# Planes and gate/up weights loaded in 2 KB pieces per partition instead of 4 KB

## The chip, the cores and the metric

The kernel runs on one core of a Trainium2 chip. The metric is the device time of one execution in microseconds (us), the median of several runs. Three runs of the kernel before gave 403.56, 402.25 and 403.62 us, a median of 403.56 us.

## The reference

The input is x, 16 x 256 tokens of 128 features in f32. A layer norm, an attention with low-rank corrections of its weights, and a second layer norm come first; then a mixture of 16 experts:

```python
scores = softmax(flat_x @ gate_w.T).T
topk_weight, topk_idx = top_k(scores, C)          # C = 512 tokens for each of 16 experts
xg = flat_x[topk_idx]
h  = gelu(xg @ Wg.T) * (xg @ Wu.T)                # 128 -> 512 -> 128
eo = (h @ Wd.T) * topk_weight[..., None]
flat_out = zeros.at[topk_idx].add(eo)             # one token can be with several experts
out = flat_out + shared_ffn(hidden_states)
```

The result is normalised and added to the tokens.

## The kernel before, in words

**Stages.** The attention takes the first 105 us or so, the search for each expert's 512 tokens and the shared FFN run up to about 170 us, then come the 16 experts, and last a sum and a layer norm. The change touches the expert stage, and two loads near the start.

**The expert stage.** GpSimd (POOL) issues the indirect transfers. gather(n) (L616 to L626) fetches the 512 tokens of expert n from the table in HBM in four indirect DMAs of 128 rows, L624. scatter(n) (L628 to L648) writes the expert's 512 output rows into a plane in HBM in four indirect DMAs, L644. POOL's order is written out: gather(0) to gather(3), then for each n gather(n + 4) and scatter(n) (L654 to L659). TensorE turns the tokens (L931), multiplies them by the gate and up weights, split into two f16 parts (L937 to L939), and by the down weights (L961). ScalarE computes the GELU and makes the high part of the weights (L1141); VectorE makes the low part (L1501), the product (L1535), and the scaled output eo (L1526).

**Planes.** Two experts share a plane of 4096 x 128 f32 (2 MB): experts 0 and 1 plane 0, and so on to experts 10 and 11; then 12 and 14 share plane 6, and 13 and 15 plane 7. The first expert of a plane writes its rows plainly, the second adds to what is there; before it does, POOL waits until the first one's rows have landed (L637):

```python
if not opens(n):
    w = written_before(n)
    pool.wait_ge(scattered[w % OB], 16 * NS * (w // OB + 1))
```

When both experts of a plane have landed, SyncE (SP) loads it back to SBUF in four transfers of 512 KB (load_plane, L444), eight token rows per partition each, that is 4 KB in one run; VectorE adds each such quarter to the sum (add_plane, L1481, with the addition in L1487). Planes 0 to 6 go this way. Plane 7 is loaded by four other transfers (L472) when scatter(15) has landed, and TensorE adds it (L1002); these are not changed. L995 puts the sum so far into the PSUM banks.

**SP's order.** SP first issues the loads of x (L398), then gate/up weights of experts 0 and 1 (L400, 512 KB each, 4 KB per partition) and their down weights (L402). In the expert stage it goes through e = 2 to 16: it waits until the two f16 parts of expert e - 2 are made, issues the gate/up weights of expert e (L457), waits for the product of expert e - 3 and issues the down weights of e - 1 (L460), and loads a plane if one is due at this e. All of SP's transfers share one DMA queue, q1; POOL's indirect ones use q0. The 16 DMA engines serve both.

**Waits on the changed transfers.** Each transfer adds 16 to its semaphore when it is complete. weights_hi (L1136) waits on gu_loaded, add_plane on plane_loaded, one semaphore for each quarter of a buffer.

Of the kernel before, what the change touches and what calls it, by code (L numbers as in the profile page):

```python
# [19 lines left out]
def pipeline(eng, body, steps, lo, hi, turn=2):  # L20


    for n in range(lo):
        body(n // turn, n % turn)
    with eng.Fori(lo // turn, hi // turn) as h:
        for k in range(turn):
            body(h, k)
    for n in range(hi, steps):
        body(n // turn, n % turn)


def stage(h, k, behind, count, turn=2):

    n = turn * h + k - behind
    if isinstance(n, int) and not 0 <= n < count:
        return None
    return n, h + (k - behind) // turn, (k - behind) % turn


def need(eng, semaphore, value):

    if not isinstance(value, int) or value > 0:
        eng.wait_ge(semaphore, value)


def build(nc, x, low_rank_in, attn_w_in, ffn_w_in, w_experts, out):
# [9 lines left out]
    GU = 2 * IC * P  # L58
# [36 lines left out]
    def closing(m):  # L95
        return SHARES[m][-1]

    with ExitStack() as ctx:
        def sb(name, shape, dt=F32):
            return ctx.enter_context(nc.sbuf_tensor(name, shape, dt))  # L100

        def sem(name):
            return ctx.enter_context(nc.semaphore(name))
# [135 lines left out]
        arrived = [xT[:, :].rearrange("p (t d) -> p t d", d=D),  # L239
                   early[:, :, :].rearrange("p c n -> p (c n)").rearrange("p (t d) -> p t d", d=D)]  # L240


        w_gu = sb("w_gu", [P, 2, GU])
# [81 lines left out]
        plane_loaded = [[sem(f"plane_loaded{i}_{seg}") for seg in range(4)] for i in range(2)]  # L325
# [7 lines left out]
        gu_loaded = [sem(f"gu_loaded{i}") for i in range(2)]  # L333
# [45 lines left out]
        planes_v = [a.rearrange("(q t) d -> q t d", q=P) for a in planes]  # L379
# [12 lines left out]
        @block.sync  # L392
        def _(sp):

            for g in range(NG):
                if g >= 4:
                    sp.wait_ge(x_loaded[g % 4], 16 * (g // 4))
                sp.dma_start(x_sb[:, 4 * g:4 * g + 4, :], x_v[:, 4 * g:4 * g + 4, :]).then_inc(x_loaded[g % 4], 16)  # L398
            for e in range(2):
                sp.dma_start(w_gu[:, e, :], w_experts[e, :, 0:GU]).then_inc(gu_loaded[e], 16)  # L400
            for e in range(2):
                sp.dma_start(w_down[:, e, :], w_experts[e, :, GU:]).then_inc(down_loaded[e], 16)  # L402

            def load_now(n, k):

                need(sp, vals_done, n - 1)
                sp.dma_start(xT_now[:, k, :], xT[:, ds(256 * n, 256)]).then_inc(xT_now_loaded[k], 16)

            def body(h, k):
                if s := stage(h, k, -1, B):  # L410
                    load_now(s[0], s[2])
                if s := stage(h, k, 4, B):

                    n, _, kk = s
                    sp.wait_ge(xr_ready, n + 1)
                    sp.dma_start(table_v[:, ds(2 * n, 2), 0:D], xr[:, kk, :, :]).then_inc(xr_stored[kk], 16)
                if s := stage(h, k, 5, B):

                    n, _, kk = s
                    sp.wait_ge(xrT_ready, n + 1)  # L420
                    sp.dma_start(xT[:, ds(256 * n, 256)], xrT[:, kk, :]).then_inc(xrT_kept[kk], 16)

            def zero(m, lo, hi):

                rows = planes[m].rearrange("(q r) d -> q (r d)", q=P).rearrange("q (b n) -> q b n", n=1024)
                sp.dma_start(rows[:, lo:hi, :], zeros.unsqueeze(1).to_broadcast([P, hi - lo, 1024])).then_inc(zeroed, 16)

            sp.wait_ge(xT_ready, NG)
            load_now(0, 0)
            pipeline(sp, body, A_STEPS, A_LO, A_HI)  # L430


            for p in range(2):
                sp.wait_ge(soft_dve[p], 5)
            sp.dma_start(table_v[:, :, D:ROW], score[:, :, :]).then_inc(score_stored, 16)
            sp.wait_ge(score_stored, 16)
            sp.dma_start(chunked[:, :, :],
                         table.rearrange("(p j) r -> p j r", j=32)[:, :, D:ROW]).then_inc(chunks_loaded, 16)
            sp.wait_ge(zeros_set, 1)
            for m in range(NPL):  # L440
                for b in range(2):
                    zero(m, 2 * b, 2 * b + 2)

            def load_plane(m):  # L444

                n, k = closing(m), m % 2
                sp.wait_ge(scattered[n % OB], 16 * NS * (n // OB + 1))
                need(sp, plane_added, 4 * (m - 1))
                for seg in range(4):
                    t = slice(8 * seg, 8 * seg + 8)  # L450
                    sp.dma_start(arrived[k][:, t, :], planes_v[m][:, t, :]).then_inc(plane_loaded[k][seg], 16)

            for e in range(2, E + 1):
                if e < E:
                    sp.wait_ge(gu_hi_ready, e - 1)
                    sp.wait_ge(gu_lo_ready, e - 1)
                    sp.dma_start(w_gu[:, e % 2, :], w_experts[e, :, 0:GU]).then_inc(gu_loaded[e % 2], 16)  # L457
                if e > 2:
                    sp.wait_ge(eo_done, e - 2)
                    sp.dma_start(w_down[:, (e - 1) % 2, :], w_experts[e - 1, :, GU:]).then_inc(down_loaded[(e - 1) % 2], 16)  # L460

                for m in range(NPL - 1):
                    if e == closing(m) + 6:
                        load_plane(m)
            for m in range(NPL - 1):
                if closing(m) + 6 > E:
                    load_plane(m)

            sp.wait_ge(scattered[(E - 1) % OB], 16 * NS * (E // OB))
            sp.wait_ge(plane_added, 4 * (NPL - 2))  # L470
            for i, (lo, hi) in enumerate(LAST_LOADS):
                sp.dma_start(arrived[(NPL - 1) % 2][:, lo:hi, :], planes_v[NPL - 1][:, lo:hi, :]).then_inc(sum_loaded[i], 16)  # L472
            for g in range(NG):
                on_dve = sum(p < 2 * g + 2 for p in ON_DVE)
                sp.wait_ge(fin_ready_pool, 2 * g + 2 - on_dve)
                need(sp, fin_ready_dve, on_dve)
                sp.dma_start(out_v[:, 4 * g:4 * g + 4, :], x_sb[:, 4 * g:4 * g + 4, :]).then_inc(stored, 16)
            sp.wait_ge(stored, 16 * NG)
# [3 lines left out]
        def _(pool):  # L482
# [79 lines left out]
            def body(h, k):  # L562
                if s := stage(h, k, 1, B):
                    n, _, kk = s
                    pool.wait_ge(exp_done, 2 * n + 2)
                    need(pool, f_var, n - 1)
                    pool.sem_inc(pool_waited, 1)
                    for j in range(2):
                        nc.gpsimd.tensor_scalar(eps_psum2[:, kk, j:j + 1], psums[:, kk, j:j + 1], psums[:, kk, j:j + 1], EPS,
                                                ALU.mult, ALU.mult).then_inc(psums_squared, 1)  # L570
# [438 lines left out]
        def _(act):  # L1009
# [126 lines left out]
            def weights_hi(n):  # L1136

                k = n % 2
                act.wait_ge(gu_loaded[k], 16 * (n // 2 + 1))
                need(act, up_done, IC * (n - 1))  # L1140
                nc.scalar.activation(w_gu_hi[:, k, :], w_gu[:, k, :], ACT.Copy, scale=W_UP).then_inc(gu_hi_ready, 1)  # L1141

# [5 lines left out]
            def gelus(n, c):  # L1148
# [3 lines left out]
                                     scale=1.0 / W_UP).then_inc(gelu_done, 1)  # L1152

            weights_hi(0)

            act.wait_ge(rank_pe, 3)
# [4 lines left out]
            for n in range(E):  # L1161
                gelus(n, 0)
                if n + 1 < E:
                    weights_hi(n + 1)
                gelus(n, 1)
                if n + 1 < E:
                    tokens_hi(n + 1)
                gelus(n, 2)
                gelus(n, 3)
# [10 lines left out]
        def _(dve):  # L1180
# [300 lines left out]
            def add_plane(m, seg):  # L1481

                t = slice(8 * seg, 8 * seg + 8)
                dve.wait_ge(plane_loaded[m % 2][seg], 16 * (m // 2 + 1))
                if m >= 1:
                    dve.wait_ge(plane_added, 4 * (m - 1) + seg + 1)
                nc.vector.tensor_tensor(hsum[:, t, :], hsum[:, t, :], arrived[m % 2][:, t, :],  # L1487
                                        ALU.add).then_inc(plane_added, 1)
# [95 lines left out]
            for m in range(NPL - 1):  # L1584
                if closing(m) + ADD_AFTER > E:
                    for seg in range(4):
                        add_plane(m, seg)
# [90 lines left out]
```

## Time and profile before

| | |
|---|---|
| runs shown, us | 403.56, 402.25, 403.62 (median 403.56) |
| profiled execution, us | 403.5 |
| its span, us | 401.3 |
| POOL busy | 265.0 us, 66% of the span, 316 instructions |
| TensorE matmul busy | 313.0 us, 78% |
| VectorE busy | 253.8 us, 63% |
| DMA queue q1 (SP) | 39200 packets, 57.16 MB |
| DMA queue q0 (POOL) | 7680 packets, 8.92 MB |

The profiled execution took 403.5 us; its span from first to last record is 401.3 us, so 2.2 us lie around it. Busy shares are over the whole span and mix stages with different limits. The issue of a DMA on SP is listed by its start and length; "landing" is the time from the issue to the completion. Indirect DMAs occupy POOL while it issues them, and count as its busy time.

### The profile page before, as it was taken

To read this page: it belongs to the slowest core of one execution; us is meant where nothing else is said; L and a number is where in the kernel's file an instruction comes from. 1 tells how busy PE (TensorE), PEld (TensorE's weight loads), DVE (VectorE), ACT (ScalarE), POOL (GpSimd) and SP (SyncE) were. 2 spreads that over 40 slices of the span, in tenths; PEclk is the share of its full clock that TensorE was granted. 3 is DMA by queue.
4 is the path that set the end of the run, shared out by engine and by line. 5 is a ranking of instruction groups with operands and counts; after the bars stand their busy time and mean duration, and the time that the engine had idled before them with its cause. 6 is when DMAs were issued, how large, how long until landed. Compare 5 with 4: busy or idle time off the path is not lost.

```text
span 401.3 us, 6449 instructions
## 1 busy us (share of the span) xinstructions
PE 313.0 (78%) x1843; PEld 218.1 (54%) x1843; DVE 253.8 (63%) x743; ACT 168.0 (42%) x416; POOL 265.0 (66%) x316
## 2 busy tenths in 40 slices
PE   3979699995679998289999998866996789815820
PEld 1967588884535665156666775543664546602300
DVE  5844376665786667656667666762884657574573
ACT  2743577763347786034344443321442232100163
POOL 4436687878333344277787787687878788785274
PEclk9998999997589999589999999995999969976975
DMA  8600023332489996044545596856658464728524
GB/s 238 215 28 27 27 86 102 118 105 79 89 226 400 403 405 272 7 113 148 155 132 127 181 276 181 278 152 236 119 186 265 107 228 60 256 26 239 205 78 131
DMA packets 47277, 67.29 MB, mean 168 GB/s; under 512 B 12624, under 2 KB 33104, under 8 KB 47248
## 3 DMA queue, kind: packets, MB, share of 16 engines
q1 hardware_dynamic: 39200, 57.16, 42.0%
q0 software_dynamic: 7680, 8.92, 11.0%
q10 hardware_dynamic: 368, 0.86, 0.7%
q8 instruction: 14, 0.23, 0.3%
q14 instruction: 15, 0.12, 0.1%
HBM read 37.30 MB, written 25.43 MB: 156 GB/s over the span
## 4 chain that ended last, share of the span: by engine, by line
PE 32%; POOL 30%; issue 13%; DVE 11%; DMA 8%; ACT 3%; POOLq 1%; SPq 1%; ACTq 0%; DVEq 0%
POOL ffn_plane L644 15%; POOL xg L624 8%; PE bank L961 4%; PE bank L859 4%; PE bank L881 3%; PE bank L884 3%; DMA ffn_plane<-eo,place 3%; PE bank L937 2%; PE bank L939 2%; PE bank L938 2%; DMA x_sb<-in_x 2%; DMA xg<-token_table,idx 2%; POOL fin_rstd L665 1%; POOL rstd L598 1%; PE bank L726 1%
## 5 line engine op out<-in xcount | busy, mean ns | idle before, releaser
L644 POOL DMA_INDIRECT ffn_plane<-eo,place x64 | 89.9, 1405 | 20.7 <-issue 18.9
L624 POOL DMA_INDIRECT xg<-token_table,idx x64 | 69.5, 1086 | 26.5 <-issue 16.5
L1151 ACT ACTIVATE gelu<-bank 128x512 f32<-128x512 f32 x64 | 38.2, 597 | 82.9 <-PE bank L939 78.3
L961 PEld LDWEIGHTS bank<-w_down,hid 128*128 128x128 f32 x512 | 59.1, 192 | 6.2 <-issue 4.9
L961 PE MATMUL bank<-w_down,hid 128*128 128x128 f32 x512 | 60.3, 276 | 1.8 <-issue 1.7
L1535 DVE TENSOR_TENSOR hid<-gelu,bank 128x512 f32<-128x512 f32 x64 | 43.9, 686 | 19.8 <-PE bank L939 19.5
L937 PE MATMUL bank<-xgT_hi,w_gu_hi 128*128 128x512 f16 x128 | 50.5, 394 | 1.5 <-DVE xgT_lo L1509 1.5
L938 PE MATMUL bank<-xgT_lo,w_gu_hi 128*128 128x512 f16 x128 | 50.4, 394 | 0.0
L939 PE MATMUL bank<-xgT_hi,w_gu_lo 128*128 128x512 f16 x128 | 50.1, 392 | 0.0
L612 POOL TENSOR_TENSOR early<-early 128x512 f32<-128x512 f32 x16 | 21.0, 1314 | 35.3 <-ACT early L1127 35.3
L1509 DVE TENSOR_TENSOR xgT_lo<-bank,xgT_hi 128x512 f16<-128x512 f32 x16 | 11.1, 691 | 26.6 <-ACT xgT_hi L1146 26.6
L1175 ACT ACTIVATE xn<-bank,fin_less,fin_rstd 128x128 f32<-128x128 f32 x32 | 11.7, 465 | 37.2 <-DVE fin_less L1619 37.2
L931 PE MATMUL bank<-ident,xg 128*128 128x128 f32 x64 | 10.9, 297 | 17.8 <-DMA xg<-token_table,idx 17.7
L1487 DVE TENSOR_TENSOR xn<-xn,xT 128x1024 f32<-128x1024 f32 x16 | 19.5, 1225 | 6.1 <-DMA xT<-ffn_plane 6.1
L939 PEld LDWEIGHTS bank<-xgT_hi,w_gu_lo 128*128 128x128 f16 x128 | 12.9, 101 | 16.4 <-issue 2.2
L1146 ACT ACTIVATE xgT_hi<-bank 128x512 f16<-128x512 f32 x16 | 9.6, 597 | 27.2 <-PE bank L931 27.2
L931 PEld LDWEIGHTS bank<-ident,xg 128*128 128x128 f32 x64 | 8.0, 150 | 22.7 <-DMA xg<-token_table,idx 21.0
L598 POOL TENSOR_TENSOR rstd<-veps,neg_half 128x4 f32<-128x4 f32 x18 | 18.3, 1017 | 2.8 <-DVE veps L1315 1.1
L1526 DVE TENSOR_TENSOR eo<-bank,weight 128x512 f32<-128x512 f32 x15 | 10.4, 692 | 15.4 <-PE bank L961 15.3
L937 PEld LDWEIGHTS bank<-xgT_hi,w_gu_hi 128*128 128x128 f16 x128 | 12.9, 101 | 12.9 <-issue 3.3
L995 PE MATMUL bank<-xn,ident 128*128 128x512 f32 x16 | 9.3, 703 | 13.6 <-DVE xn L1487 13.6
L859 PE MATMUL bank<-ffn_w,early 128*128 128x128 f32 x128 | 19.6, 302 | 0.0
(246 smaller groups left out, 699.1 us busy)
## 6 DMA issues: line engine op xcount, KB each, us to landing
ffn_plane<-hid SPq DMA_DIRECT2D x16, 1024.0 KB, 16.3
w_gu<-in_w_experts SPq DMA_DIRECT2D x16, 512.0 KB, 4.1
xT<-ffn_plane SPq DMA_DIRECT2D x16, 512.0 KB, 6.1
early<-ffn_plane SPq DMA_DIRECT2D x14, 512.0 KB, 6.5
w_down<-in_w_experts SPq DMA_DIRECT2D x16, 256.0 KB, 2.9
x_sb<-in_x SPq DMA_DIRECT2D x8, 256.0 KB, 5.1
xT_now<-xT SPq DMA_DIRECT2D x16, 128.0 KB, 2.0
token_table<-xr SPq DMA_DIRECT2D x16, 128.0 KB, 1.9
```

The lines of the kernel that those rows point to most:

```text
L598: nc.gpsimd.tensor_tensor(rstd2[:, kk, :], veps2[:, kk, :], neg_half[:, 0:4], ALU.pow).then_inc(norm_pow, 1)
L612: nc.gpsimd.tensor_tensor(shid[:, k, c, :], sgelu[:, c, :], sup[:, c, :], ALU.mult).then_inc(sh_hid, 1)
L624: nc.gpsimd.indirect_dma_start(out=xg[:, k, t, :], out_offset=None, in_=table[:, :], in_offset=bass.IndirectOffsetOnAxis(ap=idx[:, n, t:t ...
L644: nc.gpsimd.indirect_dma_start(out=planes[plane_of(n)][:, :], out_offset=bass.IndirectOffsetOnAxis(ap=place[:, n, t:t + 1], axis=0), in_=e ...
L859: last = nc.tensor.matmul(bank[5][:, j * D:(j + 1) * D], shid[:, g % 2, c, j * P:(j + 1) * P], sd[:, c, :], start=c == 0, stop=c == SC - 1)
L937: nc.tensor.matmul(dst, w_gu_hi[:, k, cols], xgT_hi[:, k, :], start=True, stop=False)
L938: nc.tensor.matmul(dst, w_gu_hi[:, k, cols], xgT_lo[:, k, :], start=False, stop=False)
L939: return nc.tensor.matmul(dst, w_gu_lo[:, k, cols], xgT_hi[:, k, :], start=False, stop=True)
L961: last = nc.tensor.matmul(made, hid[:, k, c, t * P:(t + 1) * P], w_down[:, k, c * P:(c + 1) * P], start=c == 0, stop=c == IC - 1)
L1151: nc.scalar.activation(gelu[:, c % 2, :], bank[2 + c % 2][:, :], ACT.Gelu, scale=1.0 / W_UP).then_inc(gelu_done, 1)
L1487: nc.vector.tensor_tensor(hsum[:, t, :], hsum[:, t, :], arrived[m % 2][:, t, :], ALU.add).then_inc(plane_added, 1)
L1535: nc.vector.tensor_tensor(hid[:, n % 2, c, :], gelu[:, c % 2, :], bank[4 + c % 2][:, :], ALU.mult).then_inc(hid_done, 1)
```

## The change

Each load of gate/up weights becomes two transfers of 256 KB, and each plane load eight of 256 KB instead of four of 512 KB; a run in one partition is 2 KB instead of 4 KB. The semaphores are the same, and the waits on them ask for 32 instead of 16. There are 16 more transfers for the weights and 28 more for planes 0 to 6. The bytes and all other instructions are the same.

```diff
             for e in range(2):
-                sp.dma_start(w_gu[:, e, :], w_experts[e, :, 0:GU]).then_inc(gu_loaded[e], 16)
+                for half in (slice(0, GU // 2), slice(GU // 2, GU)):
+                    sp.dma_start(w_gu[:, e, half], w_experts[e, :, half]).then_inc(gu_loaded[e], 16)
...
-                for seg in range(4):
-                    t = slice(8 * seg, 8 * seg + 8)
-                    sp.dma_start(arrived[k][:, t, :], planes_v[m][:, t, :]).then_inc(plane_loaded[k][seg], 16)
+                for piece in range(8):
+                    t = slice(4 * piece, 4 * piece + 4)
+                    sp.dma_start(arrived[k][:, t, :], planes_v[m][:, t, :]).then_inc(plane_loaded[k][piece // 2], 16)
...
-                    sp.dma_start(w_gu[:, e % 2, :], w_experts[e, :, 0:GU]).then_inc(gu_loaded[e % 2], 16)
+                    for half in (slice(0, GU // 2), slice(GU // 2, GU)):
+                        sp.dma_start(w_gu[:, e % 2, half], w_experts[e, :, half]).then_inc(gu_loaded[e % 2], 16)
...
-                act.wait_ge(gu_loaded[k], 16 * (n // 2 + 1))
+                act.wait_ge(gu_loaded[k], 32 * (n // 2 + 1))
...
-                dve.wait_ge(plane_loaded[m % 2][seg], 16 * (m // 2 + 1))
+                dve.wait_ge(plane_loaded[m % 2][seg], 32 * (m // 2 + 1))
```

## Rows read from the trace of the kernel before

**Rows 1.** The page: the chain that ended last, by engine and by line.

```profile
PE 32%; POOL 30%; issue 13%; DVE 11%; DMA 8%; ACT 3%; POOLq 1%; SPq 1%; ACTq 0%; DVEq 0%
POOL ffn_plane L644 15%; POOL xg L624 8%; PE bank L961 4%; PE bank L859 4%; PE bank L881 3%; PE bank L884 3%; DMA ffn_plane<-eo,place 3%; PE bank L937 2%; PE bank L939 2%; PE bank L938 2%; DMA x_sb<-in_x 2%; DMA xg<-token_table,idx 2%; POOL fin_rstd L665 1%; POOL rstd L598 1%; PE bank L726 1%
```

**Rows 2.** Groups on POOL, 167.5 to 367.2 us: busy, mean, idle before, releasers.

```profile
L644 POOL DMA_INDIRECT ffn_plane<-eo,place x64 | 89.9, 1405 | 20.7 <-issue 18.9 <-DMA ffn_plane<-eo,place 1.5 <-DVE weight L1493 0.3
L624 POOL DMA_INDIRECT xg<-token_table,idx x64 | 69.5, 1086 | 26.5 <-issue 16.5 <-DVE passed_sum L1466 7.3 <-DVE weight L1493 0.9
```

**Rows 3.** Timeline of POOL: start, length, instruction, idle before it and its releaser.

```profile
167.74 1.24 POOL L624 DMA_INDIRECT xg<-token_table,idx  x1 [7.33 <-DVE passed_sum L1466]
...
252.51 0.95 POOL L624 DMA_INDIRECT xg<-token_table,idx  x1 [0.31 <-issue]
254.97 1.63 POOL L644 DMA_INDIRECT ffn_plane<-eo,place  x1 [1.51 <-DMA ffn_plane<-eo,place]
...
298.64 2.04 POOL L624 DMA_INDIRECT xg<-token_table,idx  x1 [0.30 <-issue]
...
363.04 1.55 POOL L644 DMA_INDIRECT ffn_plane<-eo,place  x1 [0.30 <-issue]
364.90 2.21 POOL L644 DMA_INDIRECT ffn_plane<-eo,place  x1 [0.30 <-issue]
```

**Rows 4.** The chain in order of time, around 247 us: start, length, what.

```profile
247.43 6.70 DMA ffn_plane<-eo,place
```

**Rows 5.** Landing of L644's transfers issued in 219:224.6, 247:248, 350.5:358.8, 364.8:365.

```profile
DMA to landing us min/median/max: 2.2/2.3/2.3
...
DMA to landing us min/median/max: 6.6/6.6/6.7
...
DMA to landing us min/median/max: 3.3/3.5/3.7
...
DMA to landing us min/median/max: 4.9/4.9/4.9
```

**Rows 6.** Timeline of SP's DMA issues: start, length of all together, count.

```profile
11.49 1.11 SPq L402 DMA_DIRECT2D w_down<-in_w_experts  x2
26.43 15.18 SPq L407 DMA_DIRECT2D xT_now<-xT  x5
...
243.78 2.48 SPq L451 DMA_DIRECT2D early<-ffn_plane  x4
246.36 0.93 SPq L457 DMA_DIRECT2D w_gu<-in_w_experts  x1
...
360.35 2.07 SPq L451 DMA_DIRECT2D xT<-ffn_plane  x4
```

**Rows 7.** DMA queues in 120:140, 382:399, 243.5:254, 350.3:360: packets, MB, share of 16 engines.

```profile
q1 hardware_dynamic: 2084, 8.01, 102.0%
...
q1 hardware_dynamic: 4188, 2.08, 42.0%
...
q0 software_dynamic: 191, 0.41, 11.9%
...
q0 software_dynamic: 608, 0.33, 32.5%
```

**Rows 8.** Readers of the gate/up weights: landing of L457 and L400; ACT's timeline.

```profile
DMA to landing us min/median/max: 3.7/4.1/5.8
...
261.85 1.05 ACT L1141 ACTIVATE w_gu_hi<-w_gu 128x1024 f16<-128x1024 f32 x1
```

**Rows 9.** The end: timelines of VectorE, SP and TensorE.

```profile
369.27 1.22 DVE L1487 TENSOR_TENSOR xn<-xn,xT 128x1024 f32<-128x1024 f32 x1 [0.37 <-DMA xT<-ffn_plane]
...
369.86 1.75 SPq L472 DMA_DIRECT2D early<-ffn_plane  x4
...
373.01 1.12 PE L1002 MATMUL bank<-early,ident 128*128 128x512 f32 x2 [1.95 <-DMA early<-ffn_plane]
```

**Rows 10.** VectorE's timeline around 298 us.

```profile
298.60 1.22 DVE L1487 TENSOR_TENSOR xn<-xn,xT 128x1024 f32<-128x1024 f32 x1
```

## The prediction

> **What bounds the kernel now.** I began with the page's chain [rows 1]. TensorE and POOL share it almost evenly, but that is an average over stages: the two POOL lines in it, L644 and L624, are the scatters and gathers of the expert stage, and the changed transfers work there. So I asked for POOL's groups in that stage alone [rows 2]. The column to read is the idle time behind the bar. Apart from the 7.3 us before the very first gather, nearly all of it is "issue", the fixed gap of 0.30 us between two indirect DMAs; neither TensorE nor the product eo appears as something that POOL waited for at length. The timeline confirms it [rows 3]: the first gather starts at 167.74, the last scatter at 364.90 and ends at 367.11, and the busy and idle times of the two groups less the 7.3 us, 89.9 + 20.7 + 69.5 + 26.5 - 7.3, give 199.3 of the 199.4 us between. In this stage the time is the sum of POOL's 128 indirect DMAs. TensorE's waits for tokens lie beside it.
>
> The changed transfers go through SP's queue, not POOL's. They can therefore reach the end in three ways only: through a wait of POOL for a landing, through the length of POOL's own instructions, and through what follows the last scatter.
>
> The first of these shows once. At 254.97 POOL had been idle for 1.51 us, released by a DMA [rows 3]; the normal gap being 0.30, 1.21 us are lost. It is scatter(5), which waits for the rows of scatter(4) in the same plane. The chain shows the last DMA of scatter(4) from its issue at 247.43 for 6.70 us [rows 4]. Undisturbed, such a plain scatter lands 2.3 us after its issue; those issued between 247 and 248 took 6.6 to 6.7 [rows 5]. What was going on: SP had issued a plane load of 2 MB from 243.78 and gate/up weights at 246.36 [rows 6]. So 4.4 us of the landing belong to the queue of the load.
>
> The third way shows at the end. The last scatter, an adding one, is issued at 364.90 and lands 4.9 us later; those issued between 350.5 and 358.8, with no load under way, took 3.5 [rows 5]. Plane 6 was being loaded from 360.35 [rows 6], and its last quarter is added at 369.27 [rows 9]. That is 1.4 us too much, on the chain: the loads of plane 7 are issued at 369.86, and TensorE goes on with them at 373.01 [rows 9].
>
> **The change part by part.** *The two loads near the start* cost SP two more issues, at about 0.5 us each from the 1.11 us for two [rows 6]. SP is done with its early loads at 12.6 and next issues at 26.43, so 13.8 us of idle queue hide them. Nothing.
>
> *Fourteen weight loads and seven plane loads in the expert stage.* Four plane issues take 2.07 to 2.48 us, one weight issue 0.93 [rows 6], so a plane load keeps SP some 2.1 to 2.5 us longer, and the weights behind it start up to 3.4 us later. Those of 246.36 would be issued by about 249.8 and land within 5.8 us, at 255.6; ScalarE reads them at 261.85 [rows 8]. 6 us are left. If that cover were gone, ScalarE and then TensorE would be late, and POOL only after them. Taken at nothing. What is queued behind the added issues on SP is the down weights, which wait for a product of TensorE anyway, and the next expert's loads.
>
> *Do the pieces really become smaller?* In the stretch of zero fills, which have 4 KB runs, 2084 packets carried 8.01 MB [rows 7], 3.84 KB each with the small completion packets counted in. The runs travel whole now, so halving them is a real change. One took 102% x 16 x 20 us / 2084 = 157 ns; 512-byte runs took 42% x 16 x 17 / 4188 = 27 ns. A line through both gives an estimate of 83 ns for 2 KB, so a load keeps the engines 2 x 83 / 157, about 6%, longer: 0.3 us for 2 MB, on no path by itself.
>
> *The wait of scatter(5).* No row shows a scatter beside 2 KB pieces. The bounds: its landing keeps its excess of 4.4 us, and nothing is gained; or it loses at least 1.21 of it, and 1.21 us are gained, which is all that there is. It could also grow; that end is the third rival. I take the gain. The excess is 28 times the 157 ns of one 4 KB piece, far more than a fair turn between two queues would give, so it looks like a deep line of pieces already taken up. If that line holds a number of pieces, halving them halves it, by 2.2 us; 1.21 suffice. Late next is then POOL itself, which goes on at its own pace.
>
> *The landing of the last scatter.* The excess is 1.4 us; by the same reasoning half of it goes, 0.7 us. Bounds: 0 and 1.4. Plane 7's loads then stand in the queue right behind the last pieces of plane 6, which caps the gain near this value.
>
> *POOL's own instructions.* They stretch where VectorE runs an operation with both inputs in SBUF: the gather at 298.64 took 2.04 us instead of 0.95 [rows 3], beside an add_plane of 298.60 that lasts 1.22 [rows 10]. The last scatter took 2.21 where the one before it took 1.55. The 28 quarters added and the 16 weight splits are such operations. The change keeps their number and moves them against POOL; on average nothing, but four hits more or fewer of half a microsecond are 2 us. This is my spread, either way.
>
> **Sum:** -1.2 - 0.7 = -1.9 us, from 403.5 us of the profiled execution (which stands at the median of the runs, 403.56) to **401.6**. The step at which I call a change real is 0.5%, 2.0 us: the three runs lie 1.4 us apart, so less could hardly be told.
>
> **The rivals.** *No effect.* The line ahead of a scatter is one of bytes, not of pieces; by the rows of SP it would have issued all 2.5 MB at about 250 with the change, still well before scatter(4) lands. For it speaks that all scatters beside a load are late by similar amounts, those issued early in it too. Wait and tail stay: 403.5.
>
> *Fair turns.* Each DMA engine takes one packet from each queue in turn, so a POOL packet waits for one SP packet. In the window of the load POOL's queue shows 191 packets for up to eight transfers, few for each engine; with only adding scatters 608 for about four, some nine for each of 16 engines and transfer [rows 7]. A plain scatter with two turns would gain 2 x (157 - 83) = 0.15 us, an adding one with nine 0.67. Together 0.8: 402.7. Against it speaks the 4.4 us excess, where two turns would explain 0.3. The Trainium skill states this rule (DMA: Bandwidth & Descriptors, Queues, rings and completion order: each engine goes round the queues at the granularity of a packet); the trace agrees on whole packets but not on so small a delay.
>
> *Slower: the load crowds POOL's queue more.* Twice as many pieces stand in SP's queue and SP feeds them for longer. If a scatter then lands x later, scatter(5) waits x more, since its wait has no spare now, and the tail is x longer: 2x. It decides from x = 1.0 on. With a quarter more of the 4.4 us, x = 1.1, the time is 403.5 + 2.2 = 405.7. For it speaks that each piece has a fixed part (the 6% above); against, that a smaller piece can hardly hold an engine longer. The Trainium skill speaks against the change here too (same page, Rules for kernel authors: put many small transfers together, at least 1 MiB each; its Anatomy of one DMA gives about 2.0 us of fixed cost for a transfer). That cost, paid one after another by 28 plane transfers, would be an estimate of 56 us; the rows show transfers overlapping, four issued within 2.5 us, so I don't count it.
>
> **How the numbers follow.** Forecast 0.50, no effect 0.22, fair turns 0.12, slower 0.16. With the spread of 2 us the forecast of -1.9 gives 0.24 faster, 0.25 same, 0.01 slower; no effect 0.02, 0.18, 0.02; fair turns 0.03, 0.08, 0.01; slower 0, 0.04, 0.12. Sums: 0.29, 0.55, 0.16. The range goes from 401.6 - 2.0 = 399.6 up to the slower rival's 405.7.
>
> **What would show it.** In the changed profile POOL's group L644 should have no idle time released by a DMA; plain scatters beside a plane load should land in about 4.5 us, not 6.6; the last scatter in about 4.2; and the plane 7 loads should be issued some 1.9 us earlier. POOL's mean instruction lengths, 1405 and 1086 ns, should be nearly the same. I am wrong if landings beside loads are unchanged or longer, if POOL waits at more than one scatter, or if the two means move by more than 30 ns: 64 x 0.03 is 1.9 us, as much as the whole forecast.

## The result and the profile after

The changed kernel took 405.62 us (median of 20 runs, 402.11 to 407.77), the kernel before 403.07 us beside it (20 runs, 400.35 to 405.77): ratio 1.0069, 95% interval 1.0044 to 1.0095. It is slower by about 0.7%, where the forecast was 0.5% faster (401.6 us).

Both kernels spread over some 5 us from run to run, and the ratios leave out runs that are 1.5% above a kernel's fastest, which with such a spread takes out ordinary runs too; so medians over all runs stand beside the ratios below.

The profiled execution of the changed kernel took 402.11 us, the lowest of its 20 runs and less than the profile of before (403.5). Whoever compared the two spans alone would call the change a gain. It has to be read by stages. From the page:

```profile
span 399.9 us, 6493 instructions
...
q1 hardware_dynamic: 45536, 57.16, 42.8%
```

Against 39200 packets before there are 6336 more: 44 transfers more with 16 completion packets each are 704, and 5632 runs of 4 KB cut in two give the rest. The change does what it says. POOL's two groups, 167.5 to 363.6 us, the answer to [rows 2]:

```profile
L646 POOL DMA_INDIRECT ffn_plane<-eo,place x64 | 87.7, 1370 | 19.5 <-issue 18.3 <-DVE idx L1470 0.6 <-DVE eo L1528 0.3
L626 POOL DMA_INDIRECT xg<-token_table,idx x64 | 69.2, 1081 | 26.5 <-issue 17.7 <-DVE passed_sum L1468 7.3 <-DVE idx L1470 0.6
```

No idle time is released by a DMA any more, and the mean scatter is 35 ns shorter, 2.2 us over 64. POOL's timeline, the answer to [rows 3], with the first DMA of scatter(5) and the last scatter:

```profile
251.99 1.63 POOL L646 DMA_INDIRECT ffn_plane<-eo,place  x1 [0.30 <-issue]
...
361.97 1.55 POOL L646 DMA_INDIRECT ffn_plane<-eo,place  x1 [0.31 <-issue]
```

From the first gather (167.94 here) to the end of the last scatter POOL took 195.6 us, 3.8 less than before. Now the end. SP's timeline first, then the chain, the answers to [rows 6] and [rows 4]:

```profile
357.79 3.88 SPq L452 DMA_DIRECT2D xT<-ffn_plane  x8
368.40 1.96 SPq L474 DMA_DIRECT2D early<-ffn_plane  x4
```

```profile
361.97 6.41 DMA ffn_plane<-eo,place
368.40 3.12 DMA early<-ffn_plane
```

The last scatter landed 6.4 us after its issue; before it was 4.9 [rows 5]. The interval to watch is that between SP's two issues, plane 6's load and plane 7's, since the first waits for scatter(14) and the second for scatter(15): 368.40 - 357.79 = 10.61 us, before 369.86 - 360.35 = 9.51 [rows 6, 9]. So 1.1 us are lost there. From plane 7's issue to the end the two take 31.5 and 31.4.

Landing of plain scatters beside a plane load, for scatter(6) and scatter(10) (count, then landing):

```profile
L646 POOL DMA_INDIRECT ffn_plane<-eo,place x4: 958/968/985, 266.5 to 270.3; - x4
...
DMA to landing us min/median/max: 5.4/5.8/6.0
```

```profile
L646 POOL DMA_INDIRECT ffn_plane<-eo,place x4: 954/966/985, 317.0 to 320.8; - x4
...
DMA to landing us min/median/max: 4.0/5.6/6.2
```

The scatters beside a load land about as late as before (6.6 and 6.7 in [rows 5]; scatter(6) and scatter(10) before took 4.3 to 6.4 and 4.8 to 6.1, though they began at other distances from the start of the load). They were forecast to land in 4.5.

### The profile page after: what moved, and what is told of

It reads as the page before. It is cut to its first block, busy times and chain, and to the rows that moved or that the text cites. A ratio compares the mean times of both kernels' runs of the same rounds, so it can differ in the third digit from the quotient of the medians.

```text
span 399.9 us, 6493 instructions
## 1 busy us (share of the span) xinstructions
PE 311.2 (78%) x1843; PEld 218.1 (55%) x1843; DVE 254.3 (64%) x743; ACT 168.0 (42%) x416; POOL 262.2 (66%) x316
## 4 chain that ended last, share of the span: by engine, by line
PE 35%; POOL 28%; issue 14%; DVE 12%; DMA 6%; ACT 3%; POOLq 0%; ACTq 0%; SPq 0%; DVEq 0%
POOL ffn_plane L646 13%; POOL xg L626 8%; PE bank L963 5%; PE bank L861 3%; PE bank L939 3%; PE bank L941 3%; PE bank L940 3%; PE bank L883 3%; PE bank L886 3%; DMA xg<-token_table,idx 2%; DMA ffn_plane<-eo,place 2%; DVE hits L1394 2%; POOL fin_rstd L667 1%; DMA x_sb<-in_x 1%; POOL rstd L600 1%
## 5 line engine op out<-in xcount | busy, mean ns | idle before, releaser
L646 POOL DMA_INDIRECT ffn_plane<-eo,place x64 | 87.7, 1370 | 19.5 <-issue 18.3
L626 POOL DMA_INDIRECT xg<-token_table,idx x64 | 69.2, 1081 | 26.5 <-issue 17.7
L939 PE MATMUL bank<-xgT_hi,w_gu_hi 128*128 128x512 f16 x128 | 49.5, 387 | 1.5 <-DVE xgT_lo L1511 1.5
L940 PE MATMUL bank<-xgT_lo,w_gu_hi 128*128 128x512 f16 x128 | 49.4, 386 | 0.0
L941 PE MATMUL bank<-xgT_hi,w_gu_lo 128*128 128x512 f16 x128 | 49.3, 385 | 0.0
L1503 DVE SCALAR_TENSOR_TENSOR w_gu_lo<-w_gu,w_gu_hi 128x1024 f16<-128x1024 f32 x16 | 19.4, 1214 | 0.0
```

The lines of the kernel that those rows point to most:

```text
L626: nc.gpsimd.indirect_dma_start(out=xg[:, k, t, :], out_offset=None, in_=table[:, :], in_offset=bass.IndirectOffsetOnAxis(ap=idx[:, n, t:t ...
L646: nc.gpsimd.indirect_dma_start(out=planes[plane_of(n)][:, :], out_offset=bass.IndirectOffsetOnAxis(ap=place[:, n, t:t + 1], axis=0), in_=e ...
L939: nc.tensor.matmul(dst, w_gu_hi[:, k, cols], xgT_hi[:, k, :], start=True, stop=False)
L940: nc.tensor.matmul(dst, w_gu_hi[:, k, cols], xgT_lo[:, k, :], start=False, stop=False)
L941: return nc.tensor.matmul(dst, w_gu_lo[:, k, cols], xgT_hi[:, k, :], start=False, stop=True)
```

## The experiments

Theory A: the load of plane 6 takes longer in small pieces, and the last scatter lands with it. B: POOL's scatters wait more beside such loads. C: only VectorE's additions have shifted against POOL's instructions.

**One part of the change at a time.** `gu_only` keeps the planes as before, `planes_only` the weights; the other two cut one set of planes (weights as before):

```diff
 # plane6_only
-                for seg in range(4):
+                count = 8 if m == NPL - 2 else 4
+                rows = 32 // count
+                for piece in range(count):
...
 # planes_not6
+                count = 4 if m == NPL - 2 else 8
...
```

> Only the gate/up weights come in 2 KB runs; planes as before. Theory A (the end pays: the load of plane 6 takes longer in small pieces and the last scatter lands with it): no effect, within 0.2% of the kernel before, and from the issue of plane 6's load to the landing of the last scatter about 9.5 us as before. Theory B (POOL's scatters wait more beside a load in small pieces): a little slower, up to 0.3%, with idle time of L644 behind a DMA. Theory C (POOL's instructions are stretched more by VectorE, only because everything shifts): POOL's mean lengths of 1405 and 1086 ns move by 30 ns or more, either way.

> Only the planes come in 2 KB runs; gate/up weights as before. Theory A: slower as the changed kernel, 0.4 to 0.9%, about 10.6 us from the issue of plane 6's load to the landing of the last scatter. Theory B: slower too, 0.4 to 0.9%, but by waits of POOL: idle time of L644 behind a DMA of 2 us or more in all. Theory C: anything within 0.7% of the kernel before, explained by POOL's mean lengths.

> Only plane 6, the last that load_plane loads, comes in eight pieces; planes 0 to 5 and the weights as before. Theory A: the whole loss in this one load, 0.3 to 0.7% slower (1.1 to 2.5 us), about 10.6 us from its issue to the landing of the last scatter. Theory B: no effect, since POOL waits for no scatter after it. Theory C: no effect beyond 0.2%, since only VectorE's last four additions can shift.

> Planes 0 to 5 come in eight pieces, plane 6 in four, the weights as before. Theory A: no slower than the kernel before, perhaps 0.3% faster by the wait of scatter(5) that goes; about 9.5 us from the issue of plane 6's load to the landing of the last scatter. Theory B: 0.4 to 0.9% slower, with waits of POOL. Theory C: anything within 0.7%, explained by POOL's mean lengths.

The kernel before had a median of 404.16 us here. Medians and ratios: gu_only 403.90, 1.0005 (0.9975 to 1.0036); planes_only 405.40, 1.0016 (0.9982 to 1.0049); plane6_only 404.78, 0.9983 (0.9942 to 1.0024); planes_not6 404.50, 1.0051 (1.0012 to 1.0090). No pattern can be read from these times alone: parts of a 0.7% effect are as large as the intervals. They bear A out badly: planes_only was to be 0.4 to 0.9% slower, plane6_only 0.3 to 0.7%, and planes_not6 no slower. The interval at the end is sharper in the traces. SP's timeline of planes_not6, then of plane6_only:

```profile
359.78 1.81 SPq L453 DMA_DIRECT2D xT<-ffn_plane  x4
369.43 1.75 SPq L474 DMA_DIRECT2D early<-ffn_plane  x4
```

```profile
357.38 3.98 SPq L453 DMA_DIRECT2D xT<-ffn_plane  x8
367.63 1.75 SPq L474 DMA_DIRECT2D early<-ffn_plane  x4
```

9.65 us with plane 6 in four transfers, 10.25 in eight. gu_only has 9.61, planes_only 10.70. The interval follows plane 6 alone, as A says. B falls: in none of the four does POOL wait longer for a scatter than before. C can't be told from spread: the mean scatter took 1343 to 1381 ns in these four and the mean gather 1082 to 1135, and the largest move, 62 ns less, is in plane6_only, where only the last load was changed.

Scatter(5) did not wait in gu_only or plane6_only, which load that plane in 4 KB runs, so the wait of [rows 3] is not in every execution. But 4 KB runs show waits of its kind, at other places too. The idle time of POOL's scatter group, which was 20.7 us in [rows 2], is 19.9 in gu_only and in plane6_only and 20.7 in warm_before (below), all with planes 0 to 5 in four transfers. In the six profiles with these planes in eight 2 KB transfers it is 19.5 five times and 19.7 once. With 8 KB runs (planes_8k and planes_8k2, below) it is 21.2 and 21.3. Scatter(14), which waits for scatter(12), shows it, in gu_only, planes_8k and planes_only:

```profile
350.16 1.61 POOL L646 DMA_INDIRECT ffn_plane<-eo,place  x1 [0.71 <-issue]
...
349.72 2.67 POOL L644 DMA_INDIRECT ffn_plane<-eo,place  x1 [1.97 <-DMA ffn_plane<-eo,place]
...
351.83 1.61 POOL L644 DMA_INDIRECT ffn_plane<-eo,place  x1 [0.30 <-issue]
```

The profile gives the 0.71 no releaser, but scatter(14) begins there 0.8 us after scatter(12)'s last landing, as in planes_8k. So the change does take such waits away, about 0.8 us on average against the four profiles with 4 KB. POOL's stage, from the first gather to the end of the last scatter, took 196.7, 198.9, 194.4 and 196.0 us in this order.

planes_only shows one thing more. TensorE's timeline where plane 7 arrives, and a 4 us window from there (us; then busy PE, PEld, DVE, ACT, POOL; granted clock, DMA share, GB/s), and after them the same window of the changed kernel:

```profile
375.69 1.73 PE L1002 MATMUL bank<-early,ident 128*128 128x512 f32 x2 [2.07 <-DMA early<-ffn_plane]
377.21 1.91 PE L995 MATMUL bank<-xn,ident 128*128 128x512 f32 x2
```

```profile
375.70:379.70 4.00, 4.00 (x6) 1.68 (x7) 1.50 (x9) 0.00 (x0) 0.59 (x1) 0.57 0.92 371
```

```profile
371.60:375.60 4.00, 4.00 (x9) 1.70 (x10) 2.33 (x14) 0.00 (x0) 1.05 (x1) 1.00 1.00 369
```

TensorE had summed plane 6 for 6.3 us, then stood idle for 2.07, and in the next 4 us it had a mean granted clock of 0.57, near the lower of its two levels (1.2 and 2.4 GHz). From plane 7's issue to the end this execution took 33.3 us instead of 31.4. The idle time alone does not decide it: the changed kernel had 2.59 us of it and a clock of 1.00. That became theory F, tried below.

**Number of transfers, length of a run.** All with the weights as before, and the waits of add_plane counting accordingly:

```diff
 # eight_4k: eight transfers of 64 partitions, 4 KB runs
+                    q = slice(64 * (piece % 2), 64 * (piece % 2) + 64)
+                    sp.dma_start(arrived[k][q, t, :], planes_v[m][q, t, :])...
 # planes_1k: sixteen, t = slice(2 * piece, 2 * piece + 2)
 # planes_8k: two, t = slice(16 * piece, 16 * piece + 16)
```

after2 is the changed kernel again.

> The changed kernel again, with a second profile. Theory A (the end pays: 0.9 us more between the issue of plane 6's load and that of plane 7's, the rest of a run's difference is spread): 0.2 to 0.4% slower than the kernel before, 10.5 us between the two issues where four pieces gave 9.5 to 9.65. Theory D (the whole loss of 0.7% is real and most of it lies in POOL's stage): 0.6 to 0.9% slower, and from POOL's first gather to the end of its last scatter over 198 us.

> Planes in eight transfers of 64 partitions each, runs of 4 KB as before; weights as before. If the length of a run costs (A1): 9.5 to 9.7 us between the issues of plane 6's and plane 7's loads, time as before. If the number of transfers costs (A2: SP's issues, completion packets): 10.3 to 10.7 us, time 0.2 to 0.4% above.

> Planes in sixteen transfers of 128 KB with runs of 1 KB; weights as before. Theory A: the cost at the end grows with the number of pieces, 11.5 to 13 us between the two issues, 0.6 to 1.0% slower than before. Theory D: more of that in POOL's stage too, over 1% slower. If neither grows, the loss seen with 2 KB was not one of piece size.

> Planes in two transfers of 1 MB with runs of 8 KB; weights as before. Theory A: 9.2 to 9.5 us between the two issues, time 0 to 0.1% below before; the first quarter of a plane lands later, but nothing on the path waits for it. Theory D: POOL's stage shorter too, 0.3 to 0.5% faster.

The kernel before: 404.03 us. after2: 405.43, ratio 1.0011 (0.9972 to 1.0049), 10.46 us between the two issues, POOL's stage 199.5, which is over 198 as D said too. eight_4k: 407.31, 1.0105 (1.0067 to 1.0142), 11.75 us; its plane loads took 11.5 to 15.3 us where four transfers need 8 to 12. Both are beyond what A1 and A2 foresaw, so the run doesn't separate them. Its profile also shows the low clock: 0.57 in the 4 us after plane 7 arrives, 33.2 us from plane 7's issue to the end. planes_1k: 403.86, 1.0011 (0.9982 to 1.0040). planes_8k: 402.60, 0.9970 (0.9939 to 1.0000). SP's timelines of planes_1k and planes_8k:

```profile
359.04 7.60 SPq L451 DMA_DIRECT2D xT<-ffn_plane  x16
369.02 1.75 SPq L472 DMA_DIRECT2D early<-ffn_plane  x4
```

```profile
360.59 0.81 SPq L451 DMA_DIRECT2D xT<-ffn_plane  x2
369.75 1.75 SPq L472 DMA_DIRECT2D early<-ffn_plane  x4
```

9.98 us with 1 KB, 9.16 with 8 KB. That 1 KB is better than 2 KB was expected by no theory. The landing of scatter(10) beside a load, in planes_1k, suggests why:

```profile
DMA to landing us min/median/max: 4.1/4.3/4.4
```

SP needs 7.6 us to issue sixteen transfers, nearly as long as the load lasts, so only a short line of pieces can stand ahead of the scatter. With eight transfers SP is done in 3.9 us and the whole load stands in front of the last scatter, which is issued 4.1 to 4.9 us after the load's first transfer.

A scatter that is issued just as a load begins goes out before SP is done. The last transfer of scatter(4) does so, 0.1 to 0.2 us before SP's first issue of plane 1, in planes_8k2 (run again below), plane6_only (4 KB for this plane) and planes_only (2 KB). Its landing:

```profile
DMA to landing us min/median/max: 5.8/5.8/5.8
...
DMA to landing us min/median/max: 5.0/5.0/5.0
...
DMA to landing us min/median/max: 4.0/4.0/4.0
```

SP took 0.94, 2.27 and 4.75 us to issue the load, and alone a plain scatter lands in 2.3. Over all profiles, plain scatters' transfers issued up to 0.2 us before a load landed in 5.4 to 6.0 us with 8 KB runs, 4.3 to 5.7 with 4 KB and 3.4 to 4.0 with 2 KB. Those issued 3.2 to 3.9 us after its start, when SP is done or nearly so, landed in 5.3 to 6.7 with 4 KB (13 of them) and 5.8 to 6.7 with 2 KB (5): no sooner. The order is that of SP's pace, and the waits of scatter(14) above follow it.

**Three tests of that.** four_2k has 2 KB runs in four transfers, eight_2k_paced holds SP back so that at most 1 MB is in the queue, and quiet_loads measures a load by itself, six times near the start, each after the one before has landed (they read x, which has the layout of a plane):

```diff
 # four_2k
+                    dst = arrived[k].rearrange("p (b u) d -> p b u d", b=2)[:, :, 4 * j:4 * j + 4, :]
 # eight_2k_paced
+                    if piece >= 4 and piece % 2 == 0:
+                        sp.wait_ge(plane_loaded[k][piece // 2 - 2], 32 * (m // 2 + 1))
 # quiet_loads
+            for i, count in enumerate((4, 8, 16, 2, 4, 8)):
...
+                    sp.dma_start(arrived[1][:, t, :], x_flat[:, t, :]).then_inc(quiet[i], 16)
+                sp.wait_ge(quiet[i], 16 * count)
```

> Planes in four transfers of 512 KB, each with two separate runs of 2 KB per partition: as many issues and completions as before, but pieces as small as in the changed kernel; weights as before. If the short run costs (A1): plane 6 takes 10.5 to 10.8 us from issue to its last landing and 10.3 to 10.7 us lie between the issues of plane 6's and plane 7's loads; time 0.2 to 0.4% above before. If the number of transfers costs (A2): 9.5 to 9.7 us for both, time as before.

> Planes in eight transfers of 2 KB runs as in the changed kernel, but SP issues the fifth to eighth only as the first ones land, so that at most 1 MB of the load stands in the queue; weights as before. If a backlog in SP's queue is what makes POOL's scatters late (E): plain scatters beside a load land within 4.5 us, as with 1 KB runs, and the last scatter at the end no later than 4 us after POOL is done with it; time as before or up to 0.3% faster. If the size of a run alone counts (A1): landings of 5 to 7 us and 10.3 us or more between the two last loads remain.

> Planes in two transfers of 1 MB with 8 KB runs once more, for a narrower interval: theory A expects 0.1 to 0.4% faster than before, 9.0 to 9.4 us between the issues of the loads of planes 6 and 7.

> Near the start, six loads of 2 MB in the layout of a plane, one after another, with no scatters beside them (extra work, so the time of the kernel says nothing): in 4, 8, 16 and 2 transfers (runs of 4, 2, 1 and 8 KB), and 4 and 8 again. If a piece has a fixed cost (A1): from first issue to last landing about 7 us with 4 KB, 7.4 with 2 KB, 8 or more with 1 KB, 6.8 with 8 KB. If the loss appears only beside POOL's transfers: 2 KB and 4 KB within 0.2 us of each other.

The kernel before: 403.43 us. four_2k: 407.18, ratio 1.0123 (1.0045 to 1.0201), 375.00 - 363.25 = 11.75 us. So short runs cost without more transfers, but this form costs more than the changed kernel, and why isn't known. With eight_4k, which has long runs in more transfers and shows 11.75 us as well, neither run separates the length of a run from the number of transfers: that stays open. eight_2k_paced: 405.19, 1.0079 (1.0028 to 1.0130), 10.84 us. Its plain scatters beside loads land in 2.3 to 5.1 us. A transfer of scatter(10) issued 3.4 us after the load's start, here and in the changed kernel:

```profile
DMA to landing us min/median/max: 3.3/3.3/3.3
...
DMA to landing us min/median/max: 6.2/6.2/6.2
```

The transfers are the same and only SP's pace differs, so the line in SP's queue does set the landing, as E says. But the held-back load takes 11.2 to 13.2 us, and the kernel is 0.8% slower where E expected no loss. planes_8k2: 403.02, 1.0029 (0.9989 to 1.0069), 9.07 us; the 0.1 to 0.4% that A expected does not show.

quiet_loads is the cleanest number of the study. For each load the rows of its first and its last transfer (start, then landing), for 4, 2 and 8 KB runs:

```profile
L413 SPq DMA_DIRECT2D early<-in_x x1: 328/328/328, 18.2 to 18.2; - x1
DMA to landing us min/median/max: 4.2/4.2/4.2
...
L413 SPq DMA_DIRECT2D early<-in_x x1: 431/431/431, 19.5 to 19.5; - x1
DMA to landing us min/median/max: 7.0/7.0/7.0
...
L413 SPq DMA_DIRECT2D early<-in_x x1: 327/327/327, 26.6 to 26.6; - x1
DMA to landing us min/median/max: 3.0/3.0/3.0
...
L413 SPq DMA_DIRECT2D early<-in_x x1: 432/432/432, 29.8 to 29.8; - x1
DMA to landing us min/median/max: 5.8/5.8/5.8
...
L413 SPq DMA_DIRECT2D early<-in_x x1: 328/328/328, 45.6 to 45.6; - x1
DMA to landing us min/median/max: 5.0/5.0/5.0
...
L413 SPq DMA_DIRECT2D early<-in_x x1: 433/433/433, 46.0 to 46.0; - x1
DMA to landing us min/median/max: 7.1/7.1/7.1
```

From first issue to last landing: 19.5 + 7.0 - 18.2 = 8.3 us with 4 KB, 9.0 with 2 KB, 7.5 with 8 KB, and 10.0 with 1 KB (35.6 to 45.6). The second 4 KB and 2 KB loads took 8.2 and 9.4. Between the first and the last landing lie three transfers in 26.5 - 22.4 = 4.1 us with 4 KB, seven in 35.6 - 29.6 = 6.0 with 2 KB, one in 2.5 with 8 KB. Each transfer gives every engine 8 partitions, so a piece takes 171 ns (4.1 / 3 / 8), 107 ns and 312 ns. Each transfer has eight pieces per engine here, so a fixed cost per piece and one per transfer can't be told apart. Halving a 4 KB piece makes it 0.63 of itself, not half; in the two pairs a load of 2 MB takes 0.7 and 1.2 us longer with no scatter near, where A1 had expected 0.4. That is about the 1.1 us.

**Does the clock carry the rest?** warm_after and warm_before put two products on TensorE into the gap before plane 7 arrives; warm_8k adds the gap filler to planes_8k, with plane 5 in 1 KB runs.

```diff
             for b in range(4):
                 sum_before(b)
+            for _ in range(2):
+                nc.tensor.matmul(bank[7][:, :], ident[:, :], hsum[:, 0:4, :], start=True, stop=True)
```

> The changed kernel, as the control of the next one on the same chip. Theory F (plane 6's load takes longer, and in a part of the runs TensorE then begins the last sum at the lower clock, 1.8 us more): 0.4 to 0.7% slower than before, a wide spread of times.

> The changed kernel with two matrix products more on TensorE (their result is thrown away) between the first four sums of L997 and the arrival of plane 7, when it would wait. Theory F: the granted clock is 1.0 in the 4 us after plane 7 arrives, the median is 0.5 to 1.2 us lower than the changed kernel's and the runs lie closer together; 0.9 us of loss against before remain from the load itself. If the clock has no part in it: the same median as the changed kernel, or up to 0.4 us above.

> The kernel before with the same two extra products. Theory F: no gain, within 0.3 us of before, since its clock is up there anyway in all five profiles with 4 KB or 8 KB loads of plane 6. If it gains as much as the changed kernel does, the clock explains no difference between the two.

> Planes in two transfers with 8 KB runs, only plane 5 in sixteen with 1 KB runs (so that scatter(12) beside it lands in some 4 us and scatter(14) does not wait for it, 1.7 us in the two profiles with 8 KB), and the two extra products; weights as before. Theory A and F: 9.1 us between the issues of the loads of planes 6 and 7, no wait of POOL, 0.3 to 0.8% faster than before.

The kernel before: 403.92 us. after3: 404.03, ratio 1.0006 (0.9971 to 1.0042), 10.77 us between the issues, granted clock 1.00 where plane 7 arrives, POOL's stage 194.7. warm_after: 405.35, 1.0037 (1.0007 to 1.0068). Its clock is up too, yet it is no faster than the changed kernel: theory F falls as the carrier of the rest, though the low clock did cost planes_only's profile 1.8 us. warm_before: 403.44, 1.0023 (0.9990 to 1.0056), 9.62 us. warm_8k: 404.33, 1.0003 (0.9964 to 1.0043), 8.46 us and no wait of POOL. The gain in the interval is there, in the time it isn't, and TensorE's timeline of warm_8k says where it went:

```profile
372.43 1.88 PE L1002 MATMUL bank<-xn,ident 128*128 128x512 f32 x4
374.15 1.02 PE L1006 MATMUL bank<-early,ident 128*128 128x512 f32 x2
```

Plane 7's first transfer was issued at 369.47 and landed 3.1 us later, at 372.6, but TensorE was then busy with the two extra products (L1002) and took up plane 7 at 374.15. From plane 7's issue to the end this profile took 32.8 us instead of 31.4, so the filler ate what the earlier landing gave.

## Why the prediction was wrong

*What bounds the kernel* held. In every profile POOL works through its indirect DMAs with few gaps, the weights in two pieces cost nothing that can be seen (gu_only, 1.0005), and what changed is on the first way, POOL's waits, and on the third, after the last scatter.

*The wait of scatter(5), forecast -1.2 us.* It went, and in all six profiles with planes 0 to 5 in 2 KB runs POOL's scatters wait for next to nothing. But the size came from one execution: with 4 KB runs such waits cost 1.2, 0.4, 1.2 and 0.4 us in four profiles, at scatter(5), (7) or (14), so the term is worth about -0.8. The reason was not the one given either: scatters issued as a load begins land sooner because SP feeds eight transfers more slowly than four (4.3 to 5.7 and 3.4 to 4.0 us), not because a full line of pieces halves.

*The landing beside a load, forecast 4.5 us instead of 6.6.* This is the step that failed: "If that line holds a number of pieces, halving them halves it". Landings 3.2 to 3.9 us after the start of a load stayed at 5.8 to 6.7 us, and that of the last scatter grew. They fell clearly only where SP itself feeds slowly (1 KB: 3.8 to 4.4; held back: 2.3 to 5.1). These runs fit a line that is the part of the load which SP has issued and the engines haven't moved, and half-size pieces leave it as long as it was once SP is done. The rival "no effect" had this right. The rival of fair turns fell with the forecast: an adding scatter should have landed 0.67 us sooner and landed 1.5 later. It counted a turn as one piece; longer turns were not tested.

*The end, forecast -0.7, measured +1.1 us.* The sign came from the same step, the size from a mis-sized term. I estimated a 2 KB piece at 83 ns, by a line through 27 ns for 512 bytes and 157 for 4 KB, and so a load 6% or 0.3 us longer, "on no path by itself". Both points of that line came from stores. Measured by itself a 2 KB piece is 107 ns from landing to landing, against 171 for 4 KB, and the load is 0.7 and 1.2 us longer; whether the rest lies in the pieces' busy time or between them isn't settled. And the load is on the path, because the last scatter lands with its end: plane 6 lands at 369.2 and the scatter at 369.9 before, at 372.4 and 372.7 in after2. In six profiles with plane 6 in eight 2 KB transfers, unpaced, 10.25 to 11.43 us lie between SP's two last loads (10.61, 10.46, 10.77, 10.70, 10.25, 11.43; mean 10.70), in four with 4 KB 9.51 to 9.65 (mean 9.60). The third rival came nearest: its point of decision, x, is this 1.1 at the end; but its other half, longer waits in POOL's stage, went the other way.

*POOL's own instructions* were the right place for the spread. The mean lengths moved by 35 and 5 ns in the first profile alone. POOL's stage took 195.6, 199.5, 194.7, 198.9, 196.0 and 200.0 us in the six profiles with planes 0 to 5 in eight 2 KB transfers (mean 197.5), and 199.4, 196.7, 194.4 and 201.4 in four with 4 KB (mean 198.0): no difference that ten profiles can show, and a range of 7 us. Much of the range is the gathers: in the four longest of these ten executions (spans of 404.1 to 405.9 us) they average 1128 to 1149 ns, in the other six (398.3 to 401.3) 1079 to 1092, and 50 ns on 64 gathers are 3 us. Three of the four are of the six with 2 KB runs and one is of the four with 4 KB, too few to tell whether the change has a part in it. What makes the gathers longer isn't known.

*What stays open.* The changed kernel's medians lay 2.55, 1.40 and 0.11 us above the kernel before in the three comparisons. The traces show 1.1 us lost at the end and about 0.8 gained in POOL's waits. Whether the first number holds a further loss or is the spread of such comparisons isn't settled. In after2 and after3 POOL's stage and TensorE's clock don't carry it, but the low clock, which two of the eighteen profiles show (planes_only and eight_4k), may still take part in single runs. No version here is shown to beat the kernel before: 8 KB runs gave 0.9970 and 1.0029, with intervals that reach 1; they gain about 0.5 us at the end and lose 1.7 at scatter(14).

## What to carry to other kernels

Where a transfer on the path lands behind a bulk load on the same DMA engines, the load's whole duration counts, so there long contiguous runs help and cutting it to be polite to the other queue does not: smaller pieces shorten the line only while the issuing queue feeds slowly. Where another queue waits for something issued as the load begins, it is the other way round, and here the two nearly cancel. Price a piece from landings of back-to-back transfers of the same kind, not from busy time per packet of another. And where a kernel spreads by 1% from run to run, compare the one interval that the change touches over several profiles before believing either a total or a wait seen once.

## What was not expected of the hardware

Runs of 8, 4 and 2 KB moved 2 MB in 7.5, 8.3 and 9.0 us with nothing beside them. The Trainium skill (DMA: Bandwidth & Descriptors, Rules for kernel authors) asks for 1 MiB per transfer, and the trace agrees, 9.07 and 9.16 us at the end with 1 MB transfers against 9.6 with 512 KB. Eight transfers of 64 partitions each, with 4 KB runs, took 11.5 to 15.3 us for the same 2 MB beside POOL's work, and made the kernel 1.05% slower. Two separate 2 KB runs in one transfer were worse than the same bytes in two transfers, 11.75 us in its one profile against a mean of 10.70.
